# The embedding product of a language-model tower as one fp32r matmul over a split table

## The diff under test

The joint table is split once, in the setup, into an fp32r high part and the fp32r rest, side by side in 256 columns. The matrix of zeros and ones is written as fp32r. The embedding product becomes one fp32r matmul with 256 moving columns, into columns 128 to 383 of bank E. VectorE adds the positions to the first half, drains, and adds the second half. Both new tiles lie in the room for split operands, in a part of it that the first stage did not use.

```diff
-        onehot = room(2, P)
+        table_parts, onehot = part(8192, 2 * P), part(8192 + 2 * P, 2, P)
...
             dve.tensor_tensor(table, table, E[0:TABLE_ROWS, 0:P], ALU.add)
+            dve.drain()
+            dve.tensor_copy(table_parts[0:TABLE_ROWS, 0:P], table)
+            dve.drain()
+            dve.tensor_tensor(table_parts[0:TABLE_ROWS, P:2 * P], table, table_parts[0:TABLE_ROWS, 0:P].bitcast(F32), ALU.subtract)
             dve.drain().then_inc(a_prep_dve, 1)
...
                     wait(dve, em_done, j + 5)
-                    dve.tensor_tensor(t0, E[:, P:2 * P], pos, ALU.add).then_inc(em_evac, 1)
+                    dve.tensor_tensor(t0, E[:, P:2 * P], pos, ALU.add)
+                    dve.drain()
+                    dve.tensor_tensor(t0, t0, E[:, 2 * P:3 * P], ALU.add).then_inc(em_evac, 1)
                     dve.drain()
                     wait(dve, rs1_ready, j + 4, own=True)
                     stats(st1, mv1, t0).then_inc(mv1_ready, 1)
...
                     wait(pe, o_added, j)
-                    pe.matmul(E[:, P:2 * P], onehot[0:TABLE_ROWS, par, :], table, start=True, stop=True).then_inc(em_done, 1)
+                    pe.matmul(E[:, P:3 * P], onehot[0:TABLE_ROWS, par, :], table_parts[0:TABLE_ROWS], start=True, stop=True).then_inc(em_done, 1)
```

## The program it belongs to

```python
tok_emb = token_table[input_ids]
pos_emb = pos_table[:Tv][None, :, :]
row_ids, col_ids = _build_2d_ids(input_ids)
rc = jnp.concatenate([row_table[row_ids], col_table[col_ids]], axis=-1)
spatial = jnp.einsum('btd,ed->bte', rc, w_spatial)
mask = ((input_ids >= 0) & (input_ids <= 9)).astype(tok_emb.dtype)[..., None]
x = tok_emb + pos_emb + spatial * mask
x = (x - mu) * jax.lax.rsqrt(var + LN_EPS) * ln_gamma + ln_beta
```

```python
h = _L0_tok_ref(x, ...)
h = h + _L0_attn_ref(_layernorm(h, axis=-1), ...)   # the embedding and this layer are one stage of the kernel
```

## The kernel as it stood

| | |
|---|---|
| time before, median of 3 runs | 1825.9 us (1824.63 to 1826.64) |
| profiled execution, its own time | 1825.89 us |
| span of its trace | 1824.1 us |
| mean granted TensorE clock | 0.938 of full speed |
| TensorE matmul busy (PE) | 1601.3 us, 88% |
| TensorE weight load busy (PEld) | 1341.8 us, 74% |
| VectorE busy (DVE) | 1301.1 us, 71% |
| ScalarE busy (ACT) | 1150.1 us, 63% |
| GpSimd busy (POOL) | 953.4 us, 52% |

### One profiled run, no edit

How to read it: one execution, slowest core, us unless ns; L and a number is a source line. 1 busy time by engine, 2 the same in 40 slices (tenths; PEclk the granted TensorE clock), 3 DMA queues, 4 the chain that set the end, 5 groups by cost and what they waited for, 6 DMA issues and landing times.

```text
span 1824.1 us, 43570 instructions
## 1 busy us (share of the span) xinstructions
PE 1601.3 (88%) x10639; PEld 1341.8 (74%) x10640; DVE 1301.1 (71%) x3796; ACT 1150.1 (63%) x3804; POOL 953.4 (52%) x1774
## 2 busy tenths in 40 slices
PE   3999999999999968999999998789999991428887
PEld 2999999999999956776777776467777771318776
DVE  6788888888888865767777677568888875514544
ACT  0666666666666655777777774169999991025554
POOL 2455555555555522555555552047767763756555
PEclk8999999999999977999999999979999996559999
DMA  7900001000000100000000000000000003113330
GB/s 223 143 0 0 0 0 46 0 0 0 0 0 0 33 1 1 1 1 0 0 0 0 0 1 0 1 2 18 11 12 17 11 18 108 43 28 51 50 44 17
DMA packets 58342, 40.16 MB, mean 22 GB/s; under 512 B 10642, under 2 KB 54064, under 8 KB 58056
## 3 DMA queue, kind: packets, MB, share of 16 engines
q1 hardware_dynamic: 46008, 33.24, 8.3%
q0 software_dynamic: 12272, 6.22, 2.5%
HBM read 22.00 MB, written 20.11 MB: 23 GB/s over the span
## 4 chain that ended last, share of the span: by engine, by line
PE 63%; DVE 10%; issue 9%; DVEq 6%; ACT 5%; POOLq 3%; POOL 2%; SPq 1%; DMA 1%; ACTq 0%
PE bank L289 20%; PE bank L1815 7%; PE bank L1611 6%; PE bank L1635 6%; PE bank L1603 6%; PE bank L1835 3%; PE bank L1643 3%; ACT bank L1473 3%; DVE parts L1183 3%; PE bank L1827 2%; DVEq L1369 2%; DVEq L1374 2%; POOL sorted_x L723 1%; PE bank L1821 1%; POOLq L319 1%
## 5 line engine op out<-in xcount | busy, mean ns | idle before, releaser
L289 PE MATMUL bank<-parts 128*128 128x512 f32 x2304 | 599.3, 406 | 18.4 <-DVE parts L1183 4.5
L289 PEld LDWEIGHTS bank<-parts 128*128 128x128 f32 x2304 | 417.8, 190 | 145.0 <-DVE parts L1183 61.3
L636 POOL TENSOR_TENSOR parts<-arena,parts 128x512 fp32r<-128x512 f32 x128 | 164.6, 1286 | 196.9 <-ACT parts L1466 196.9
L1407 ACT ACTIVATE arena<-bank,small 128x128 f32<-128x128 f32 x512 | 179.9, 378 | 82.9 <-DVE small L1094 82.9
L1473 ACT ACTIVATE bank<-bank,vecT 128x512 f32<-128x512 f32 x256 | 169.5, 662 | 97.6 <-PE bank L289 96.3
L1516 ACT ACTIVATE arena<-bank,small 128x128 f32<-128x128 f32 x512 | 179.5, 385 | 2.2 <-DVE small L1313 2.2
L735 POOL DMA_INDIRECT out<-arena x71 | 109.7, 1546 | 82.2 <-DVE arena L1385 78.8
L1215 DVE TENSOR_TENSOR bank<-bank,arena 128x512 f32<-128x512 f32 x128 | 89.3, 698 | 81.3 <-ACT bank L1473 81.3
L1414 ACT ACTIVATE arena<-bank 128x512 f32<-128x512 f32 x128 | 76.5, 597 | 112.1 <-PE bank L289 107.2
L1570 ACT ACTIVATE arena<-bank,arena 128x128 f32<-128x128 f32 x284 | 81.0, 368 | 84.2 <-PE bank L1873 84.2
L1815 PE MATMUL bank<-arena 64*128 64x256 f32 x512 | 130.1, 410 | 1.1 <-ACT arena L1516 1.0
(11 more groups left out here) (371 smaller groups left out, 3602.9 us busy)
## 6 DMA issues: line engine op xcount, KB each, us to landing
sorted_x<-empty SPq DMA_DIRECT2D x1, 6772.5 KB, 62.4
arena<-sorted_x SPq DMA_DIRECT2D x71, 64.5 KB, 1.8
out<-big SPq DMA_DIRECT2D x16, 256.0 KB, 2.3
wide<-ids_rows SPq DMA_DIRECT2D x3, 896.0 KB, 11.0
big<-in_L_ffn_w SPq DMA_DIRECT2D x1, 2048.0 KB, 9.3
con<-in_constants SPq DMA_DIRECT2D x1, 1685.5 KB, 7.1
out<-arena POOLq DMA_INDIRECT x71
sorted_x<-wide,arena POOLq DMA_INDIRECT x64, 2.3
```

The source lines that it names most:

```text
L289: last = eng.matmul(dst, lhs[a], rhs[b], start=start and k == 0, stop=stop and k == 2)
L636: pool.tensor_tensor(hid_lo[:, c % 4], hid[:, (c // 2) % 2], hid_hi[:, c % 4].bitcast(F32), ALU.subtract).then_inc(lo_even, 1)
L1407: last = act.activation(prob[:, c, :], C[h][:, k * P:k * P + P], ACT.Exp, bias=negm[:, c:c + 1], scale=SCALE, accum_out=rsum[:, c:c + 1])
```

## Expected

The prediction took TensorE, its matmuls following without a gap, to bound the attention steps. From 1825.9 us it took 6.5 for the matmul and added 2.2 for setup and fill: 1821.6 us, range 1817.5 to 1828.

## On the chip

The edit hardly moved the run time (+0.26%).

The changed kernel takes 1830.2 us (median of 18 runs, 1826.08 to 1832.52) against 1825.1 us before (18 runs, 1823.62 to 1827.29): the ratio is 1.0026 with a 95% interval of 1.0019 to 1.0032, so it is slower by 3.5 to 5.8 us. The profiled execution took 1829.73 us, with a span of 1827.9 us.

A forecast was written before the change was run, and what follows sets the result against it.

The forecast's parts named there:

- VectorE's slack: Attention steps: VectorE's waits of 0.64 us per step absorb most of the added work; load 8.80 to 9.25 us, under 9.33.
- What the matmul gives: TensorE in attention steps: one fp32r matmul, 0.115 us, replaces 0.224 us; 0.109 less per step, 6.5 us over 60 steps.
- What the add costs: VectorE in attention steps: second add and drain take 0.45 us more per step, 29 us in all, mostly hidden.
- The fill: Setup and first steps: about 0.9 us for the table's split plus 1.3 us for longer adds, 2.2 us together.
- The other way that the prediction allowed for: Attention steps: half of 0.45 us reaches TensorE; 14 us more, 6.5 less, plus 2.2: 1836 us (chance of slower 0.14).

## Looking back

### Why the prediction was wrong

The forecast was 1821.6 us, a gain of 4.3 us; measured were 1830.2 us against 1825.1, a loss of 5.1. The step that failed is the one on VectorE's slack: all of VectorE's waits for TensorE, 0.64 us per step, were taken as time that it could give, so that its load of 8.80 us per step would rise to 9.25 with the second add and stay under TensorE's new period of 9.33. In fact VectorE could give only some 0.34 to 0.38 us per step (both estimated below), and with the change the steps took 9.483 us. The prediction had named this as its weak place, with 0.08 us per step to spare.

- **Main cause.** The second add made VectorE the limit of the steps. With VectorE's copies of the first weight product cut from 512 to 256 columns, and all else of the change kept, the steps fell from 9.483 to 9.347 us and the time to 1822.75 us, 0.9984 of the kernel before (interval 0.9975 to 0.9993); the same cut in the unchanged kernel left its steps at 9.44 us. And with the second add and the split of the table beside the old fp32 product, the steps were 9.483 us too, though TensorE's own pace with that product is 9.44: the changed kernel's pace is that of VectorE's program.
- **What the matmul gives: right but for its size.** Half of a 512-column fp32r matmul in place of two fp32 instructions was to save 0.109 us per step. With the new matmul and a single add per step, the steps went from 9.44 to 9.347 us, 0.093 less, and the kernel took 1820.9 us (ratio 0.9976). In the changed kernel only the first five full steps had that pace.
- **What the add costs: too high.** 0.45 us was read from the first add's start to the statistics' start. But the 0.16 us of idle time before the statistics was there already and stays; from the first add to the second it is 301.11 to 301.47, 0.36 us.
- **VectorE's slack: wrong, and this decided.** The waits table named 21.0 us for the scores and 14.7 us for the attention output over 56 steps, 0.64 us per step, and all of it was taken as slack. Only the second is. The idle time ahead of the maximum of the scores was 0.22 and 0.50 us in turn before; with the second add alone VectorE comes to it late, 1.45 to 1.50 us after the scores have started instead of 1.10 and 1.17, and it still is 0.21 and 0.47. So it is VectorE's own. A drain and the turn of the loop stand there in the program; the profile puts the time down to the matmul, which was the last semaphore to come. The output's wait was 0.23 and 0.30 us in turn; without it, in the changed kernel, the operation that had waited starts 0.08 us before the former operation's record ends, so 0.34 us per step could be used by this estimate. The second add takes 0.36. By these numbers it is just too long for a TensorE step of 9.44 us; measured, it just fits there (steps of 9.44 us with the second add alone), so the estimate is some hundredths short. Beside a TensorE step of 9.35 us, which leaves VectorE 0.09 us less, the add does not fit.
- **A second cost that was not in the forecast.** The gap at the turn of VectorE's loop is 0.60 us in the changed kernel, and 0.47 to 0.50 in the kernel before, with the new matmul alone and with the second add alone. The loop holds two steps, so that is some 0.06 us per step of the 0.136 by which VectorE's 9.483 us exceed TensorE's 9.347; the other 0.08 or so is the second add. Without the longer gap the steps would have been about 9.42 us, an estimate from these numbers, and most of the gain would still have been lost. (9.42 less the add's 0.36 is a load of 9.06 us before the change, or 0.38 us to give in a step of 9.44.) The gap grew when the split of the table was put in the setup beside the second add; 60 drains ahead of the loop did not bring it back but made another idle time longer, and the steps 9.535 us. That these idle times move with the program in front of the loop is shown, by one trace of each kernel. What makes them is open.
- **The fill: right.** 2.2 us were expected for the setup and the first steps. From the table's last sum (L1071) to the first score matmul it takes 21.18 us after and 19.32 before, 1.9 more; with the split and the new matmul, but one add, it was 0.6 more, and with the second add alone 1.0. These are single readings: with the shorter copies alone, which leave the setup as it was, the same stretch took 0.45 us more.

The sum as measured in the profiles: 1.9 us in setup and fill, and 2.0 us over the 63 steps (0.4 of it in the step that ends the embedding, 10.08 instead of 9.65 us), 3.9 in all, inside the interval of 3.5 to 5.8 us for the loss. That the two spans differ by nearly the same, 3.8 us, is chance: in the changed kernel's trace the table's last sum came 1.1 us earlier (26.89 instead of 27.98), and what follows the last score matmuls took 1.0 us longer; the change touches neither part. None of the matmul's 0.093 us per step, some 5 us over the 54 steps after the first ones, reaches the end: those steps are 0.043 us longer than before. The other way that the prediction allowed for, in which VectorE's slack can't be used and half of a 0.45 us add reaches TensorE in each step, was right in kind and too large in size at 1836 us.

### What to carry to other kernels

Before work is moved from a full engine to one that seems to have time, test each wait that is to pay for it: compare when the engine starts with when its releaser was done, in a kernel where the engine has time to spare; an idle time that stays the same when the engine runs late is its own and no slack. Here VectorE had 9.06 to 9.10 us of work and overhead in a step of 9.44 that TensorE set, and a change that took 0.09 us from TensorE and gave 0.36 to VectorE was settled by the second. A busy share of 100% does not show that an engine sets the pace: TensorE has 500.00 us of 500 in both kernels between 100 and 600 us, because its records overlap and hide the stalls. Nor does the chain that ended last show it safely: with 60 more drains ahead of the loop, and steps of 9.535 us, TensorE has 63% of it, as in the kernel before. The distance of steps shows the stalls, and a second kernel in which one engine alone is relieved shows whose they are.

### What the runs showed of the hardware

The Trainium skill, in "Perfetto Trace Analysis", under "Tensor Engine Instruction (MATMUL, LD_WEIGHTS)", says that the end of a TensorE record is estimated from the instruction's size and a delay of SBUF, and not observed. The trace agrees: in the changed kernel the matmul ahead of a late weight load is recorded until 307.59 us, past that load's start at 307.47 and past the next matmul's at 307.50, so TensorE is shown without a gap in a step in which it waits.

Two small GpSimd operations of the normalisation became longer although nothing in them changed, and GpSimd's busy time between 100 and 600 us rose from 268.01 to 301.73 us. The timeline of the changed kernel, with VectorE's product of the probabilities (L1133 here, L1129 before) beside them:

```profile
309.25 0.69 DVE L1133 TENSOR_TENSOR arena<-arena,small 128x512 f32<-128x512 f32 x1
309.32 0.68 POOL L578 TENSOR_TENSOR small<-small 128x1 f32<-128x1 f32 x1
...
310.10 0.69 DVE L1133 TENSOR_TENSOR arena<-arena,small 128x512 f32<-128x512 f32 x1
...
310.15 0.69 POOL L580 TENSOR_SCALAR small<-small 128x1 f32<-128x1 f32 x1 [0.16 <-issue]
```

and of the kernel before:

```profile
316.88 0.19 POOL L578 TENSOR_TENSOR small<-small 128x1 f32<-128x1 f32 x1
...
316.99 0.69 DVE L1129 TENSOR_TENSOR arena<-arena,small 128x512 f32<-128x512 f32 x1
...
317.23 0.50 POOL L580 TENSOR_SCALAR small<-small 128x1 f32<-128x1 f32 x1 [0.16 <-issue]
```

The first of them (L578) takes 0.19 us when it starts before VectorE's product. Each of the three that start within a product lasts until 0.05 us or so after that product has ended. The Trainium skill, in "SBUF — State Buffer", under "Who interferes with whom", says that a VectorE instruction with two SBUF inputs contends with a GpSimd instruction that reads SBUF, and that the port pair they share is an exclusive lock; the trace agrees, with 0.68 us in place of 0.19. Here these two operations cost nothing: the next user of their result on VectorE (L1152) starts at 312.67, 1.8 us after the second has ended, and GpSimd's next operation begins at 312.22, after an idle time of 1.38 us in which it waits for VectorE.

The idle time at the turn of VectorE's loop, 0.47 to 0.60 us every two steps, was not expected, nor that it and another idle time of the loop change by about 0.1 us with what stands ahead of the loop.
